# Contracting all 128 rows in the row product, with zeros copied over the last maximum

## The chip, the core and the metric

The kernel runs on one core of a Trainium2 chip. A core has five engines with their own instruction queues: TensorE (PE in the profile, its weight loads PEld) multiplies, VectorE (DVE) and ScalarE (ACT) work elementwise and can read and write PSUM, GpSimd (POOL) works elementwise on SBUF, SyncE (SP) issues the DMAs. The engines wait for each other by semaphores alone. The metric is the time of one execution on the device in microseconds (us), lower is better.

## The reference

The reference is one transformer layer with conditioning on 8 sequences of 512 tokens and width 512, all in float32. Cut to what is computed:

```python
cond = silu(c) @ wc.T + bc
sh1, sc1, g1, sh2, sc2, g2 = jnp.split(cond, 6, axis=-1)
h = _ln(x) * (1.0 + sc1) + sh1
x = x + g1 * _gqa_attn(h, wq, wk, wv, wo)     # 16 query heads of 32, 4 key heads
h = _ln(x) * (1.0 + sc2) + sh2
x = x + g2 * (gelu(h @ w1.T + b1) @ w2.T + b2)
```

In `_gqa_attn` each of the four key heads (a group g) serves four query heads (r = 0 to 3); scores are scaled by 1/sqrt(32) and go through a softmax over 512 keys.

## The kernel before

Products run with operands in float32r, each split into a high part and the rest, so that one product becomes three (high by high, high by low, low by high). In most of the kernel these are three matmuls that add up in PSUM. In the scores they are one matmul: the head has only 32 numbers, so the three pairs are stacked on 96 partitions. `k_stack[:, g, :]` has the high part of the keys on rows 0 to 31 and 32 to 63 and the low part on 64 to 95; `q_stack[:, g, r, :]` has the queries' high, low and high part there. SP makes these stacks by DMA from `k_part` and `q_part` (`stack_k`, L476, and `stack_q`, L481: twelve DMAs of 32 rows for each group, three for each r, which count on the semaphore `q_stacked[g % 2][r]`).

Attention goes through 8 sequences b, 4 groups g and 16 beats a group. In a beat TensorE makes one score product (`scores`, L1150: 128 keys by 512 queries, all 128 rows of both stacks contracted), one row product (`rows`, L1137) and, by a table (`FILL`), parts of the projections of this, the next and the last sequence. The row product serves the softmax's maximum. It makes scores with queries on the partitions, 128 queries by 512 keys, 16 of them for a group, and DVE takes each row's negated maximum (`row_max`, L898). When 16 are there, TensorE transposes them (`turn_max`), ACT and DVE split them into a high and a low row (`max_row`), and `stack_max` (L489) lays these two rows by DMA on partitions 96 and 97 of `q_stack[:, g]`. There `k_stack` is 1.0, set once by GpSimd, so that the score product subtracts the maximum by itself and ACT only takes exp (L741). Partitions 98 to 127 of `k_stack` are zero. The row product must not subtract anything; it contracts rows 0 to 95 only (`STACK` is 96, `SHIFT` 98).

The row products of a group run from beat 11 two groups ahead to the end of the group before; the stacks are laid ahead of that. SP's order is written out in `sequence` (L543): after the first score of group 1 it stacks Q3 (`stack_q(u, 3)`), then loads the gate and the residual of the last sequence (`load_resid(b - 1)`: L472 and L474), then the x of a sequence ahead, then a key stack, then the maximum of group 2. The other stacks are behind waits for the first score of groups 0, 2 and 3.

GpSimd adds up the probabilities of a group in three adds of 128x2048 (`add_probs`, L607), and after group 0 the first quarter of the residual of the last sequence (`add_resid`, L614), which waits for that load. TensorE makes the softmax's sums from the result (`sums`, L1173) in beat 5 of the group after, behind the packed value products (`values`, L1159, four heads side by side in the array). In `FRONT`, the order before the first sequence, r0 to r15 are the row products of the first group.

After the attention the MLP of all sequences runs, which the change doesn't touch.

Of the kernel before, what the change touches and what calls it, by code (L numbers as in the profile page):

```python
# [14 lines left out]
P = 128  # L15
B, N, D = 8, 512, 512
HKV, R, HD = 4, 4, 32
DFF = 2048
TT = N // P
# [8 lines left out]
STACK = 3 * HD  # L28
SHIFT = STACK + 2
# [276 lines left out]
def attention(nc, f32, f32r, ALU, ACT, AX, sb, ps, sem, as_f32, seq_dram, ident, cond_cols, bias_cols, neg_half, norm_bufs,  # L306
# [4 lines left out]
    with ExitStack() as st:  # L311
# [4 lines left out]
        k_stack = sb(st, "k_stack", [P, HKV, N], f32r)  # L316
        q_stack = sb(st, "q_stack", [P, HKV, R, N], f32r)
# [10 lines left out]
        row_bank = [ps(st, f"row_bank{i}", [P, N]) for i in range(2)]  # L328
# [22 lines left out]
        row_ready, row_taken = sem("row_ready"), sem("row_taken")  # L351
# [49 lines left out]
        STACKED = 3 * 16  # L401
# [32 lines left out]

            return b * (HKV * TT * R) + (g * TT + kt) * R

        def queries_stacked(b, g):
            return b * (HKV // 2 * STACKED) + (g // 2 + 1) * STACKED

        def rowed(b, g, has_next):  # L440

# [23 lines left out]
        def on_sync(sp):  # L465
            def load_x(src, b):
                sp.dma_start(xa[:, :, :], seq_dram(src, b)).then_inc(x_loaded, 16)

            def load_resid(b):
                if b > 0:  # L470
                    sp.wait_ge(x1_stored, b * 16)
                sp.dma_start(gate_now[:, :], gate_dram[bass.ds(b, 1), 0, :].partition_broadcast(P)  # L472
                             .rearrange("p a d -> p (a d)")).then_inc(gate_loaded, 16)
                sp.dma_start(resid[:, :, :], seq_dram(x, b)).then_inc(resid_loaded, 16)  # L474

            def stack_k(g):  # L476
                for row, part in ((0, 0), (1, 0), (2, 1)):
                    sp.dma_start(as_f32(k_stack[HD * row:HD * row + HD, g, :]),
                                 as_f32(k_part[part][HD * g:HD * g + HD, :])).then_inc(k_stacked[g], 16)

            def stack_q(u, g):  # L481

                sp.wait_ge(proj_taken["dve"], u.taken(f"Q{g}"))
                for r in range(R):
                    for row, part in ((0, 0), (1, 1), (2, 0)):
                        sp.dma_start(as_f32(q_stack[HD * row:HD * row + HD, g, r, :]),  # L486
                                     as_f32(q_part[g % 2][part][HD * r:HD * r + HD, :])).then_inc(q_stacked[g % 2][r], 16)

            def stack_max(b, g):  # L489
                sp.wait_ge(row_taken, row_no(b, g, ROWS) + 1)  # L490
                for part in range(2):
                    row = as_f32(q_stack[STACK + part:STACK + part + 1, g, :, :])
                    sp.dma_start(row.rearrange("o r n -> o (r n)"), as_f32(max_row[part][:, :])).then_inc(max_stacked, 16)

            def load_raw(name, w):
                sp.dma_start(raw[name], w.rearrange("(o p) i -> p o i", p=P)).then_inc(raw_loaded[name], 16)

            def load_part(i):
                load_raw(f"c{i}", wc[D * i:D * i + D, :])

            def load_bias(i):
                sp.dma_start(cond_rows[i], bc[D * i:D * i + D].rearrange("(a d) -> a d", a=1).partition_broadcast(B)
                             .rearrange("p a d -> p (a d)")).then_inc(bias_loaded[i], 16)

            def before():
                u = before_units()
                sp.dma_start(c_row, cond).then_inc(c_loaded, 16)
                load_part(0)
                load_bias(0)
                load_bias(1)  # L510
                load_part(1)
                load_x(x, 0)
                load_raw("k", wk)
                load_raw("v", wv)
                load_raw("q", wq)
                load_part(2)
                sp.wait_ge(w_turned, w_of("Wc0.3") + 1)
                load_raw("o", wo)
                load_bias(2)
                load_part(3)  # L520
                load_bias(3)
                load_part(4)
                load_bias(4)
                sp.wait_ge(w_turned, w_of("Wc1.3") + 1)
                load_part(5)
                load_bias(5)
                sp.dma_start(b1_rows[:, :], b1.rearrange("(j p) -> j p", p=P)).then_inc(b1_loaded, 16)
                sp.wait_ge(proj_ready, u.ready("T3"))
                load_x(x, 1)
                sp.wait_ge(proj_taken["dve"], u.taken("K"))  # L530
                stack_k(0)
                stack_q(u, 0)
                stack_k(1)
                stack_q(u, 1)
                stack_max(0, 0)
                stack_k(2)
                sp.wait_ge(part_biased, 6)
                for i, part in enumerate((2, 5)):
                    sp.dma_start(gate_dram[:, i, :], cond_rows[part]).then_inc(gates_stored, 16)
                sp.wait_ge(gates_stored, 32)  # L540
                sp.wait_ge(multiplied, len(products))

            def sequence(b, has_last, has_next, is_second_last=False):  # L543
                u = seq_units(b, has_last, has_next)
                if has_last:
                    sp.wait_ge(keys_scored, exps_no(b, 0, 0))
                stack_k(3)
                stack_q(seq_units(b - 1, b > 1, True) if has_last else before_units(), 2)
                stack_max(b, 1)
                sp.wait_ge(keys_scored, exps_no(b, 1, 0))  # L550
                stack_q(u, 3)
                if has_last:
                    load_resid(b - 1)
                if has_next:
                    sp.wait_ge(proj_ready, u.ready("T3"))
                    if is_second_last:
                        load_x(x1_dram, 0)
                    else:
                        load_x(x, b + 2)
                    sp.wait_ge(proj_taken["dve"], u.taken("K"))  # L560
                    stack_k(0)
                stack_max(b, 2)
                if has_next:
                    sp.wait_ge(keys_scored, exps_no(b, 2, 0))
                    stack_k(1)
                    stack_q(u, 0)
                stack_max(b, 3)
                if has_next:
                    sp.wait_ge(keys_scored, exps_no(b, 3, 0))
                    stack_k(2)  # L570
                    stack_q(u, 1)
                    stack_max(b + 1, 0)
                if has_last:
                    store_x1(sp, b - 1)

            def after(b):

                for g in range(HKV):
                    sp.wait_ge(k_stacked[g], b * STACKED + STACKED)
                    for i in range(2):  # L580
                        sp.wait_ge(q_stacked[i][g], queries_stacked(b, 2))
                load_resid(b)
                for j in range(RING):
                    load_weights(sp, j)

            before()
            sequence(0, False, True)
            for b in range(1, B - 2):
                sequence(b, True, True)
            sequence(B - 2, True, True, is_second_last=True)  # L590
            sequence(B - 1, True, False)
            after(B - 1)

        def on_gpsimd(pool):
# [66 lines left out]
        def on_scalar(act, weights_high):  # L661
# [44 lines left out]
            def q_high(b, g, u, is_first=False):  # L706
                act.wait_ge(proj_ready, u.ready(f"Q{g}"))
                if not (is_first and g < 2):
                    for r in range(R):
                        act.wait_ge(q_stacked[g % 2][r], queries_stacked(b, g) - STACKED)  # L710
                nc.scalar.activation(q_part[g % 2][0][:, :], proj_bank[u.bank(f"Q{g}")][:, :], ACT.Copy,
                                     scale=SCORE_SCALE).then_inc(q_hi, 1)

# [352 lines left out]
        def on_tensor(pe, turn_weights):  # L1066
# [61 lines left out]
            def rows(b, g, i):  # L1128

                if i == 0:  # L1130
                    pe.wait_ge(k_stacked[g], b * STACKED + STACKED)
                if i % TT == 0:
                    pe.wait_ge(q_stacked[g % 2][i // TT], queries_stacked(b, g))
                if not (isinstance(b, int) and b == 0 and g == 0 and i < 2):
                    pe.wait_ge(row_taken, row_no(b, g, i) - 1)
                r, qt = i // TT, i % TT
                nc.tensor.matmul(row_bank[(g + i) % 2][:, :], q_stack[0:STACK, g, r, qt * P:qt * P + P],  # L1137
                                 k_stack[0:STACK, g, :], start=True, stop=True).then_inc(row_ready, 1)

            def turn_max(b, g):  # L1140
                pe.wait_ge(row_taken, row_no(b, g, ROWS))
# [528 lines left out]
```

## Time and profile before

| what | value |
|---|---|
| median of 3 runs | 1463.69 us (1463.34 to 1464.05) |
| the profiled execution's own time | 1462.65 us |
| its span, first to last instruction | 1460.9 us |
| TensorE busy | 1433.4 us, 98% of the span |
| VectorE, ScalarE, GpSimd busy | 49%, 48%, 39% |
| row products L1137 | 512 of 96x512, 410 ns mean |
| score products L1150 | 512 of 128x512, 429 ns mean |
| DMA issues of L486 (stacks of queries) | 384 of 64 KB |

The profile is of one execution. Times in a timeline count from the first instruction. A matmul's end is modelled, and matmuls overlap, so the distance between two starts tells what one costs; a busy time doesn't. "Idle before" is the time in which the engine had nothing running ahead of the instruction, with what ended it. An entry with x12 is twelve instructions in a row, with the time from the start of the first to the end of the last.

### The profile page before, as it was taken

The numbers are of one execution on the slowest core, as the hardware profiler recorded it, in microseconds if no ns is written. First come the engines' busy times: TensorE is split into PE (matmuls) and PEld (weight loads), VectorE is DVE, ScalarE is ACT, GpSimd is POOL, SyncE is SP. The second block draws the span as 40 slices with busy tenths as digits, with TensorE's granted clock in tenths as the row PEclk, the third lists the DMA queues.
The fourth block names the chain that finished last, engine by engine and source line by source line (L and its number), as shares of the span: only waits on it lengthen the run. The fifth ranks groups of instructions, "written<-read, shape, count | busy, mean of one in ns | idle before, by whom it ended". The sixth has DMA issues, their size and how long they took to land.

```text
span 1460.9 us, 19071 instructions
## 1 busy us (share of the span) xinstructions
PE 1433.4 (98%) x7021; PEld 1042.0 (71%) x7021; DVE 708.7 (49%) x1205; ACT 708.2 (48%) x1274; POOL 569.4 (39%) x230
## 2 busy tenths in 40 slices
PE   7899999999999999999999999999999999999998
PEld 5655666656656665665588888888888888888887
DVE  6877777776867787677534321222212122131212
ACT  6376758575666758575644423333233332323321
POOL 2067587676868687675310210121201212012210
PEclk9999999999999999999999999999999999999999
DMA  8232322324232322322352210201102020020100
GB/s 301 67 83 56 107 59 83 104 84 116 78 105 55 106 82 82 112 85 59 124 151 80 72 66 1 93 0 52 41 0 93 0 70 23 0 93 0 65 1 29
DMA packets 68435, 105.15 MB, mean 72 GB/s; under 512 B 10552, under 2 KB 19784, under 8 KB 68368
## 3 DMA queue, kind: packets, MB, share of 16 engines
q1 hardware_dynamic: 68368, 104.27, 23.2%
q8 instruction: 40, 0.66, 0.2%
q14 instruction: 27, 0.22, 0.1%
HBM read 55.44 MB, written 16.81 MB: 49 GB/s over the span
## 4 chain that ended last, share of the span: by engine, by line
PE 90%; DVE 5%; ACT 1%; POOL 1%; issue 1%; DMA 1%; SPq 1%; DVEq 0%; ACTq 0%; POOLq 0%
PE up L1613 24%; PE acc L1625 24%; PE proj_bank L1082 14%; PE key_bank L1150 8%; PE pv_bank L1159 7%; PE row_bank L1137 7%; DVE neg_max L898 3%; PE sum_bank L1173 2%; POOL probs_sum L607 1%; PE turn L1599 1%; PE proj_bank L1092 1%; SPq L486 1%; PE key_bank L1193 0%; ACT probs L741 0%; PE turn L1379 0%
## 5 line engine op out<-in xcount | busy, mean ns | idle before, releaser
L898 DVE TENSOR_REDUCE neg_max<-row_bank 128x1 f32<-128x512 f32 x512 | 337.4, 684 | 141.0 <-PE row_bank L1137 136.7
L741 ACT ACTIVATE probs<-key_bank 128x512 f32<-128x512 f32 x512 | 299.8, 598 | 163.2 <-PE key_bank L1150 159.8
L1613 PE MATMUL up<-h,w_t 128*128 128x512 f32 x1536 | 369.9, 390 | 0.0
L1625 PE MATMUL acc<-w_t,hidden 128*128 128x512 f32 x1536 | 369.6, 390 | 0.0
L1625 PEld LDWEIGHTS acc<-w_t,hidden 128*128 128x128 f32 x1536 | 287.9, 188 | 59.3
L1613 PEld LDWEIGHTS up<-h,w_t 128*128 128x128 f32 x1536 | 286.9, 188 | 58.5
L1544 DVE TENSOR_TENSOR hidden<-up,hidden 128x512 fp32r<-128x512 f32 x128 | 88.5, 692 | 482.6 <-ACT hidden L1495 482.6
L1486 ACT ACTIVATE up<-up,bias_cols 128x512 f32<-128x512 f32 x128 | 84.8, 662 | 421.9 <-PE up L1613 421.9
L607 POOL TENSOR_TENSOR probs_sum<-probs_sum,probs 128x2048 f32<-128x2048 f32 x59 | 271.8, 4607 | 14.4 <-ACT probs L741 7.9
L1150 PE MATMUL key_bank<-q_stack,k_stack 128*128 128x512 f32 x512 | 217.8, 429 | 2.6 <-ACT probs L741 2.5
L1137 PE MATMUL row_bank<-k_stack,q_stack 96*128 96x512 f32 x512 | 204.4, 410 | 4.2 <-DVE neg_max L898 3.6
L1457 POOL TENSOR_TENSOR y<-y,resid 128x512 f32<-128x512 f32 x30 | 37.8, 1293 | 365.1 <-DVE y L1553 365.1
L607 POOL TENSOR_TENSOR probs_sum<-probs 128x2048 f32<-128x2048 f32 x31 | 142.4, 4595 | 90.2 <-ACT probs L741 90.2
L1150 PEld LDWEIGHTS key_bank<-q_stack,k_stack 128*128 128x128 f32 x512 | 96.4, 189 | 83.5 <-issue 49.2
L1137 PEld LDWEIGHTS row_bank<-k_stack,q_stack 96*128 96x128 f32 x512 | 96.7, 189 | 39.8 <-DVE neg_max L898 17.0
L1159 PE MATMUL pv_bank<-probs,v 128*32 128x512 f32 x1024 | 123.1, 598 | 0.0
L1082 PE MATMUL proj_bank<-h,wq_t 128*128 128x512 f32 x384 | 110.4, 401 | 0.0
L1082 PE MATMUL proj_bank<-wo_t,attn 128*128 128x512 f32 x336 | 94.0, 394 | 0.0
L1434 POOL TENSOR_TENSOR rstd<-var_eps,neg_half 128x4 f32<-128x4 f32 x7 | 7.1, 1018 | 213.2 <-DVE var_eps L1530 213.2
L1082 PEld LDWEIGHTS proj_bank<-h,wq_t 128*128 128x128 f32 x384 | 72.3, 190 | 21.0 <-issue 5.9
L1495 ACT ACTIVATE hidden<-up 128x512 fp32r<-128x512 f32 x128 | 76.7, 599 | 11.6
L614 POOL TENSOR_TENSOR resid<-resid,gated 128x512 f32<-128x512 f32 x32 | 40.7, 1286 | 99.0 <-DMA resid<-in_x_dram 69.1
(155 smaller groups left out, 1129.4 us busy)
## 6 DMA issues: line engine op xcount, KB each, us to landing
q_stack<-spare SPq DMA_DIRECT2D x384, 64.0 KB, 2.0
xa<-in_x_dram SPq DMA_DIRECT2D x8, 1024.0 KB, 9.6
resid<-in_x_dram SPq DMA_DIRECT2D x8, 1024.0 KB, 7.0
x_scratch<-resid SPq DMA_DIRECT2D x8, 1024.0 KB, 4.5
xa<-x_scratch SPq DMA_DIRECT2D x8, 1024.0 KB, 5.7
spare<-in_L_cond_w_dram SPq DMA_DIRECT2D x32, 256.0 KB, 3.0
resid<-x_scratch SPq DMA_DIRECT2D x8, 1024.0 KB, 6.6
out_dram<-y SPq DMA_DIRECT2D x7, 1024.0 KB, 4.2
```

Of the source, the lines that this page charges most:

```text
L607: nc.gpsimd.tensor_tensor(probs_sum[:, :, :], first_in[:, :, :], probs[kt][:, :, :], ALU.add).then_inc(added, 1)
L741: nc.scalar.activation(probs[kt][:, r, :], key_bank[r % 2][:, :], ACT.Exp).then_inc(exp_done, 1)
L898: nc.vector.tensor_reduce(out=neg_max[:, g % 2, i:i + 1], in_=row_bank[(g + i) % 2][:, :], op=ALU.max, axis=AX.X, negate=True).then_inc(ro ...
L1082: last = nc.tensor.matmul(bank, lhs(i, kt), rhs(j, kt), start=(kt == 0 and (i, j) == (0, 0)), stop=(kt == KD - 1 and (i, j) == (1, 0)))
L1137: nc.tensor.matmul(row_bank[(g + i) % 2][:, :], q_stack[0:STACK, g, r, qt * P:qt * P + P], k_stack[0:STACK, g, :], start=True, stop=True). ...
L1150: nc.tensor.matmul(key_bank[r % 2][:, :], k_stack[:, g, kt * P:kt * P + P], q_stack[:, g, r, :], start=True, stop=True).then_inc(keys_scor ...
L1159: last = nc.tensor.matmul(pv_bank[HD * r:HD * r + HD, :], v[:, kt, g * HD:g * HD + HD], probs[kt][:, r, :], start=(kt == 0), stop=(kt == T ...
L1486: nc.scalar.activation(up[j % 2][:, :], up[j % 2][:, :], ACT.Gelu, bias=bias_cols[:, j:j + 1]).then_inc(gelu_done, 1)
L1495: nc.scalar.activation(hidden[j % 2][0][:, :], up[j % 2][:, :], ACT.Copy).then_inc(hid_hi, 1)
L1544: nc.vector.tensor_tensor(hidden[j % 2][1][:, :], up[j % 2][:, :], as_f32(hidden[j % 2][0][:, :]), ALU.subtract).then_inc(hid_split, 1)
L1613: last = nc.tensor.matmul(up[j % 2][:, :], w1_t[i][:, kt, j * P:j * P + P], h[k][:, kt, :], start=(kt == 0 and n == 0), stop=(kt == KD - 1 ...
L1625: last = nc.tensor.matmul(acc[tt][:, :], hidden[j % 2][i][:, tt * P:tt * P + P], w2_t[k][:, j, :], start=(j == 0 and n == 0), stop=(j == N ...
```

## The change

The row product contracts all 128 rows of both stacks, as the score product does. Partitions 96 and 97 of `q_stack[:, g]` hold the maximum of the sequence before by then, so `stack_q` first copies two rows of zeros over them, from partitions 98 and 99 of `k_stack`: one more DMA for each stack, 16 KB in two rows of 8 KB, issued on SP ahead of the twelve copies of queries. It counts on the semaphore of r = 0, whose counts grow from 48 to 64 for a stack (`queries_stacked` takes r now). SP waits once for `consts_ready`, so that the zeros are there. The waits of ACT, of TensorE and the last ones of SP on these semaphores take the new counts.

```diff
-        def queries_stacked(b, g):
-            return b * (HKV // 2 * STACKED) + (g // 2 + 1) * STACKED
+        def queries_stacked(b, g, r):
+
+            each = STACKED + 16 if r == 0 else STACKED
+            return b * (HKV // 2 * each) + (g // 2 + 1) * each
...
             def stack_q(u, g):
 
                 sp.wait_ge(proj_taken["dve"], u.taken(f"Q{g}"))
+                sp.dma_start(as_f32(q_stack[STACK:SHIFT, g, :, :]).rearrange("o r n -> o (r n)"),
+                             as_f32(k_stack[SHIFT:SHIFT + 2, :, :]).rearrange("o g n -> o (g n)")).then_inc(q_stacked[g % 2][0], 16)
                 for r in range(R):
...
                 stack_k(0)
+                sp.wait_ge(consts_ready, 1)
                 stack_q(u, 0)
...
-                        sp.wait_ge(q_stacked[i][g], queries_stacked(b, 2))
+                        sp.wait_ge(q_stacked[i][g], queries_stacked(b, 2, g))
...
-                        act.wait_ge(q_stacked[g % 2][r], queries_stacked(b, g) - STACKED)
+                        act.wait_ge(q_stacked[g % 2][r], queries_stacked(b, g - 2, r))
...
-                    pe.wait_ge(q_stacked[g % 2][i // TT], queries_stacked(b, g))
+                    pe.wait_ge(q_stacked[g % 2][i // TT], queries_stacked(b, g, i // TT))
...
-                nc.tensor.matmul(row_bank[(g + i) % 2][:, :], q_stack[0:STACK, g, r, qt * P:qt * P + P],
-                                 k_stack[0:STACK, g, :], start=True, stop=True).then_inc(row_ready, 1)
+                nc.tensor.matmul(row_bank[(g + i) % 2][:, :], q_stack[:, g, r, qt * P:qt * P + P],
+                                 k_stack[:, g, :], start=True, stop=True).then_inc(row_ready, 1)
```

## Rows read from the trace of the kernel before

**Rows 1.** Page, costliest groups: weight loads; busy us, mean ns, idle before, releaser.

```profile
L1150 PEld LDWEIGHTS key_bank<-q_stack,k_stack 128*128 128x128 f32 x512 | 96.4, 189 | 83.5 <-issue 49.2
L1137 PEld LDWEIGHTS row_bank<-k_stack,q_stack 96*128 96x128 f32 x512 | 96.7, 189 | 39.8 <-DVE neg_max L898 17.0
```

**Rows 2.** TensorE's timeline (start us, us taken), sequence 3, group 3: an unbroken stretch's ends.

```profile
376.10 0.86 PE L1082 MATMUL proj_bank<-h,wq_t 128*128 128x512 f32 x3
...
381.46 0.40 PE L1137 MATMUL row_bank<-k_stack,q_stack 96*128 96x512 f32 x1
```

**Rows 3.** TensorE's timeline in the front: the first query projection and what follows.

```profile
36.58 2.96 PE L1082 MATMUL proj_bank<-h,wq_t 128*128 128x512 f32 x12
39.38 0.60 PE L1193 MATMUL key_bank<-ident,probs_sum 128*128 128x128 f32 x4
```

**Rows 4.** TensorE's timeline, sequence 3, group 2, beat 5.

```profile
361.11 0.40 PE L1137 MATMUL row_bank<-k_stack,q_stack 96*128 96x512 f32 x1
361.44 1.92 PE L1159 MATMUL pv_bank<-probs,v 128*32 128x512 f32 x16
363.18 1.04 PE L1173 MATMUL sum_bank<-probs_sum,ones 128*32 128x512 f32 x8
```

**Rows 5.** Timeline of SP's DMA issues, sequence 3, group 1.

```profile
332.00 8.15 SPq L486 DMA_DIRECT2D q_stack<-spare  x12
...
340.82 0.47 SPq L474 DMA_DIRECT2D resid<-in_x_dram  x1
```

**Rows 6.** GpSimd's timeline, sequence 3, groups 1 and 2.

```profile
347.57 1.30 POOL L614 TENSOR_TENSOR resid<-resid,gated 128x512 f32<-128x512 f32 x1 [9.12 <-DMA resid<-in_x_dram]
...
353.55 9.36 POOL L607 TENSOR_TENSOR probs_sum<-probs_sum,probs 128x2048 f32<-128x2048 f32 x2
```

**Rows 7.** Timelines of GpSimd and TensorE: last adds and sums in sequences 1, 4, 6.

```profile
188.04 9.36 POOL L607 TENSOR_TENSOR probs_sum<-probs_sum,probs 128x2048 f32<-128x2048 f32 x2
...
197.46 1.06 PE L1173 MATMUL sum_bank<-probs_sum,ones 128*32 128x512 f32 x8
...
435.94 9.34 POOL L607 TENSOR_TENSOR probs_sum<-probs_sum,probs 128x2048 f32<-128x2048 f32 x2
...
445.98 1.04 PE L1173 MATMUL sum_bank<-probs_sum,ones 128*32 128x512 f32 x8
...
602.20 9.37 POOL L607 TENSOR_TENSOR probs_sum<-probs_sum,probs 128x2048 f32<-128x2048 f32 x2
...
611.90 1.04 PE L1173 MATMUL sum_bank<-probs_sum,ones 128*32 128x512 f32 x8
```

**Rows 8.** Chain of waits, sequence 7, from 660 us (start us, us, what).

```profile
662.99 0.53 SPq L486
...
669.26 1.65 SPq L486
...
675.96 0.69 DVE gated L948
```

**Rows 9.** Timeline of SP's DMA issues in the front: two stores of 8 rows.

```profile
69.55 0.65 SPq L539 DMA_DIRECT2D gate_scratch<-gated  x2
```

**Rows 10.** Timelines of SP and TensorE in the front, around the first row products.

```profile
40.93 7.49 SPq L486 DMA_DIRECT2D q_stack<-spare  x12
...
44.31 0.70 PE L1137 MATMUL row_bank<-k_stack,q_stack 96*128 96x512 f32 x2
...
46.61 1.09 PE L1137 MATMUL row_bank<-k_stack,q_stack 96*128 96x512 f32 x2 [0.47 <-DVE neg_max L898]
```

**Rows 11.** Page, DMA issues: count, KB each, median us from issue to landing.

```profile
q_stack<-spare SPq DMA_DIRECT2D x384, 64.0 KB, 2.0
```

**Rows 12.** Timelines of SP and TensorE, sequence 7: the stack of Q2 and its row product.

```profile
645.71 8.18 SPq L486 DMA_DIRECT2D q_stack<-spare  x12
...
657.15 0.40 PE L1137 MATMUL row_bank<-k_stack,q_stack 96*128 96x512 f32 x1
```

**Rows 13.** Waits of SP's queue: us in total, times, longest us.

```profile
SPq L493 <- DVE max_row L903: 188.6, 31, 18.2
```

## What I expected, and why

> **What bounds the kernel now.** I read the page first, then TensorE's timeline, then what TensorE waits for, and last the queue that the change lengthens. The page has TensorE busy for 98% of the span, so a change counts in two ways only: by what a matmul of its own costs, and by what it makes TensorE wait for.
>
> The weight loads of the row product (96 rows) and of the score (128 rows) last the same, 189 ns each over 512 instructions [rows 1]. A busy time on TensorE is modelled and overlaps its neighbour, so I go by starts. In group 3 of sequence 3 there is a stretch in which nothing waits: 24 matmuls, six of them row products and six scores, start between 376.10 and 381.46 us, which is 5.36 us over 23 steps or 233.0 ns each [rows 2]. Twelve query projections, all of 128 rows with no row product among them, run from 36.58 to 39.38 us, 233.3 ns each [rows 3]. A real change of the array's shape can be seen: from a row product to the packed value product (128*32) the step is 361.44 - 361.11 = 0.33 us in place of 0.23 [rows 4]. Between 96 and 128 contracted rows no such step appears.
>
> What TensorE does wait for, once in a sequence, hangs on the SP queue. In sequence 3 SP stacks Q3 with twelve issues from 332.00 and only then issues the load of resid at 340.82 [rows 5]. GpSimd has been idle for 9.12 us when that load has landed and add_resid starts at 347.57; then come its three sums of probabilities, the last two as one piece of 9.36 us from 353.55, so they end at 362.91 [rows 6]. TensorE's sums (L1173), which need the last of these, start at 363.18 [rows 4], 0.27 us later. The same chain stands in sequences 1 to 6. The gap between GpSimd's end and TensorE's start is 0.06 in sequence 1 (197.40 to 197.46), 0.70 in sequence 4 (445.28 to 445.98), 0.33 in sequence 6 (611.57 to 611.90) [rows 7]; sequence 5 is as 1, sequence 2 as 6. Where it is 0.06 TensorE has stalled already, so the cover is the gap less 0.06: 0, 0.27, 0.21, 0.64, 0 and 0.27 us for sequences 1 to 6. In sequence 7 the chain of waits goes straight through the queue: the issues of L486 from 662.99 on, the last one long (1.65), then the gate's load, DVE's gated product at 675.96, and from there row maxima and row products [rows 8]. There the cover is nothing.
>
> **The change part by part.** *128 rows in place of 96 in 512 row products.* Step and load are equal in the rows above, so I take 0. The two stretches are read to 0.01 us over 23 and 12 steps, so a step may be off by about 1 ns; with two steps that touch each row product the bound is 512 x 2 x 1 ns, or 1.0 us either way. Row maxima on DVE read the same 128x512 bank as before.
>
> The Trainium skill, "TensorEngine Tiling (Array Packing)", section Key Properties, says that changing the tiling mode drains TensorE; if 96 contracted rows were a mode of their own, it would speak for this change. The trace shows that price at the packed products and none at 96 rows; the sum goes by the trace, and what the rule would give is the first rival.
>
> *One copy of zeros for each of 32 stacks.* It is issued on SP ahead of the twelve copies of queries, so everything behind it in that queue moves by its issue time, call it D. The trace has no two-row copy. Twelve copies of 32 rows take 7.49 us, 0.62 each [rows 10]; the nearest in shape, two stores of 8 rows, take 0.65 together, 0.33 each [rows 9]. I take D = 0.33, as it is the nearer to two rows. The bounds are 0 (an issue can't give time back) and 0.63, the price of a query copy [rows 10]; long issues occur too, the one of 1.65 above [rows 8].
>
> Where D is covered and where not:
> - First stack, in front. The row product r0 starts at 44.31, right when the third of the copies issued from 40.93 has landed (a copy takes 2.0 us from issue to landing [rows 11]: 40.93 + 2 x 0.62 + 2.0 = 44.17); it moves by D to about 44.65. The third row product starts at 46.61 after 0.47 us idle behind DVE's maxima [rows 10], and that idle time takes the shift. Cost 0, at most 0.3 if the shift is 0.63.
> - Stacks in steady work. The tightest is Q2 of sequence 7: twelve issues from 645.71, of which the first three carry r = 0, and the row product that needs them starts at 657.15 [rows 12]. The third is issued at some 646.95 and landed 2.0 us later, so 8 us are left. The same semaphore now waits for the zeros too, 16 KB in two rows, which were issued first. Cost 0.
> - The waits that move with it: ACT's wait before it overwrites q_part asks for the same landings through changed counts, and consts_ready was given by GpSimd long before 40 us. Cost 0.
> - Score and maximum: stack_max comes to its wait on DVE's max_low early, 31 times out of 32 and 188.6 us in total, 6 us each [rows 13], so an issue more ahead of it is hidden.
> - Resid and gate behind stack_q(u, 3), sequences 1 to 7. Here nothing hides D beyond the cover above. What waits behind it is POOL's add_resid, then add_probs, then TensorE's sums; in sequence 7 DVE's gate.
>
> So TensorE loses, by sequence: 0.33, 0.06, 0.12, 0, 0.33, 0.06 and 0.33, together 1.23 us, say 1.2. At D = 0.63 it is 0.63 + 0.36 + 0.42 + 0 + 0.63 + 0.36 + 0.63 = 3.0. At D = 0 it is 0. TensorE has hardly an idle moment afterwards in which to regain it.
>
> The profiled execution took 1462.65 us, so the sum is 1462.65 + 0 + 1.2 = 1463.85. That execution lies 1.04 below the median of 1463.69, so on the median's footing I forecast **1464.9**.
>
> **The rivals.** *Faster: the row shape does cost.* If entering the packed product from 96 rows, rather than the packing, made the step of 0.33, all 64 blocks of value products would each give back 0.10 us: 6.4 us, 1457.3. For it: in the two blocks I compare, a row product always stands ahead of the block. Against it: equal loads [rows 1] and equal steps between 96 and 128 rows [rows 2, 3]. Chance 0.08.
>
> *Nothing to be seen.* The issue is so short, or ACT's and DVE's slack later in the group takes the stall so fully, that nothing is left: 1463.7. For it: the gap of 0.70 in sequence 4, which hides all of it [rows 7]. Against it: the stalls of sequences 1 and 5 and the chain of sequence 7 [rows 7, 8] show no cover. Chance 0.20.
>
> *Slower: the zeros cost SP as much as a copy of queries, or more.* The place is the same, the queue ahead of resid and gate. It decides from D = 0.62, where the loss passes 2.9 us. With D = 0.63 it gives 1463.7 + 3.0 = 1466.7; with an issue of the long kind, D = 1.2, it is 1.2 + 0.93 + 0.99 + 0.56 + 1.2 + 0.93 + 1.2 = 7.0, or 1470.7. For it: copies from SBUF to SBUF take 0.62 whatever their order [rows 10], and long issues occur [rows 8]. Against it: half as long an issue for 8 rows [rows 9]. Chance 0.18.
>
> **How the numbers follow.** The forecast itself has 0.54. From about 0.2% on, that is 2.9 us, a measurement of this kernel can tell a change from none. Faster than 1460.8 is the first rival: 0.08. Within 2.9 us are the forecast and the second rival: 0.54 + 0.20 = 0.74. Slower than 1466.6 is the third: 0.18. The low end is 1463.7 less 1.0 for the row product and 0.4 for the spread of the runs: 1462.3. The high end is 1463.7 + 3.0 + 1.0 + 0.3 = 1468.0, which takes in the lower half of the slow rival. Left out are the fast rival and that rival's upper half, some 0.17.
>
> **What would show it.** In the profile after, the row product's weight load should still be 189 ns, and stretches without waits should step by 233 ns. If steps fall near the row products or ahead of the packed ones, the first rival holds. The zeros' issue should last about 0.3 us on SP, and the resid load should start that much later after the first L486 issue of its group. TensorE's sums after group 1 should stand 0.06 behind GpSimd's last add in most sequences. If the issue lasts 0.6 and the total still doesn't move, my account of the cover is wrong; if the sums follow GpSimd no closer than now, D isn't what counts.

## The result, and the profile after

The changed kernel took 1465.93 us (median of 11 runs, 1464.13 to 1469.78; the longest at a mean granted TensorE clock of 0.948, the others at 0.995 to 0.998), the kernel before beside it on the same chip 1462.92 (11 runs, 1460.87 to 1464.05). The ratio is 1.0021, with an interval from 1.0012 to 1.003: 3.0 us slower, right at the 0.2% that I had named as the border between "the same" and "slower". I had forecast 1464.9, in a range of 1462.3 to 1468.0, so the time lies well inside it, but the shift is two and a half times the 1.2 us that I had summed up. The profiled execution took 1464.93 us, with a span of 1463.0 (before: 1462.65 and 1460.9).

Lines in the code have moved by 5: the row product is L1142 now, the score L1155, the softmax's sums L1178, GpSimd's adds L612 and L619. The zeros are issued in L486, the queries in L490, the gate and the residual in L474 and L476.

From the page of after: busy times, the shares of the chain that ended last, and the weight loads of score and row product.

```profile
PE 1432.3 (98%) x7021; PEld 1039.7 (71%) x7021; DVE 708.7 (48%) x1205; ACT 707.9 (48%) x1274; POOL 569.9 (39%) x230
...
PE 84%; DVE 5%; POOL 3%; SPq 3%; DMA 2%; ACT 2%; issue 1%; DVEq 0%; ACTq 0%; POOLq 0%
...
L1155 PEld LDWEIGHTS key_bank<-q_stack,k_stack 128*128 128x128 f32 x512 | 96.2, 188 | 83.8 <-issue 49.2
L1142 PEld LDWEIGHTS row_bank<-k_stack,q_stack 128*128 128x128 f32 x512 | 96.3, 188 | 43.2 <-DVE neg_max L903 19.5
```

In the chain before, TensorE had 90% and SP's queue, GpSimd and the DMAs 1% each. Now TensorE has 84%, and the three together 8%: more of the end hangs on the queue that the change lengthens. The weight loads of the two forms are still equal, as in [rows 1].

The place is SP's queue in group 1. First its timeline in sequence 2 of the kernel before (start us, us taken), then the same stretch of after:

```profile
249.16 7.49 SPq L486 DMA_DIRECT2D q_stack<-spare  x12
...
257.32 0.47 SPq L474 DMA_DIRECT2D resid<-in_x_dram  x1
```

```profile
249.59 0.63 SPq L486 DMA_DIRECT2D q_stack<-k_stack  x1
250.26 7.50 SPq L490 DMA_DIRECT2D q_stack<-spare  x12
257.80 0.58 SPq L474 DMA_DIRECT2D gate_now<-gate_scratch  x1
258.43 0.47 SPq L476 DMA_DIRECT2D resid<-in_x_dram  x1
```

From the first issue of the stack to the residual's load it was 257.32 - 249.16 = 8.16 us; it is 258.43 - 249.59 = 8.84. The copy of zeros pushes the queue by 0.68 us. The median of its 32 issues is 0.61 us, and some 0.04 lie between two issues. I had taken 0.33.

Who waits for that, in the same sequence of after (timelines of DVE, GpSimd and TensorE; in brackets the idle time and what ended it):

```profile
263.33 0.69 DVE L953 TENSOR_TENSOR gated<-proj_bank,gate_now 128x512 f32<-128x512 f32 x1 [0.69 <-DMA gate_now<-gate_scratch]
...
266.49 1.30 POOL L619 TENSOR_TENSOR resid<-resid,gated 128x512 f32<-128x512 f32 x1 [10.49 <-DMA resid<-in_x_dram]
272.48 9.36 POOL L612 TENSOR_TENSOR probs_sum<-probs_sum,probs 128x2048 f32<-128x2048 f32 x2
...
279.72 1.92 PE L1164 MATMUL pv_bank<-probs,v 128*32 128x512 f32 x16
281.90 1.06 PE L1178 MATMUL sum_bank<-probs_sum,ones 128*32 128x512 f32 x8 [0.26 <-POOL probs_sum L612]
```

GpSimd ends at 272.48 + 9.36 = 281.84 and TensorE's sums start 0.06 later, with a stall of 0.26: that is the chain of my prediction. The first line is not in it. DVE, too, stands still in this sequence, for the gate, which is loaded just ahead of the residual. In the chain of waits after, this is the path of sequence 2 from 257.80 on: gate, gated product, row maximum, row product (start us, us, what):

```profile
257.80 5.43 DMA gate_now<-gate_scratch
...
263.33 0.69 DVE gated L953
...
264.68 0.50 PE row_bank L1142
```

The waits on the two loads, first of before, then of after (us in total, times, longest us):

```profile
PEld sum_bank L1173 <- POOL probs_sum L607: 3.8, 7, 1.0
DVE gated L948 <- DMA gate_now<-gate_scratch: 1.7, 1, 1.7
```

```profile
PEld sum_bank L1178 <- POOL probs_sum L612: 5.6, 7, 1.2
DVE gated L953 <- DMA gate_now<-gate_scratch: 4.0, 5, 1.4
PE sum_bank L1178 <- POOL probs_sum L612: 0.6, 2, 0.3
```

How much six sequences take is read from TensorE's timeline, from the first score of sequence 1 to that of sequence 7. Before, then after:

```profile
146.60 0.48 PE L1150 MATMUL key_bank<-q_stack,k_stack 128*128 128x512 f32 x1
...
644.01 0.47 PE L1150 MATMUL key_bank<-q_stack,k_stack 128*128 128x512 f32 x1
```

```profile
145.93 0.47 PE L1155 MATMUL key_bank<-q_stack,k_stack 128*128 128x512 f32 x1
...
646.57 0.47 PE L1155 MATMUL key_bank<-q_stack,k_stack 128*128 128x512 f32 x1
```

That is 497.41 and 500.64 us. So the spans differ like this: the part up to sequence 1 is 0.67 shorter, sequences 1 to 6 are 3.23 longer, what follows is some 0.4 shorter, together 2.1. The loss is in sequences in which the stack of Q3 stands ahead of loads. Sequence 7 is one of these too, but in this pair of executions it shows no loss: in the kernel before, one query copy took 1.65 us there [rows 8], so that the gate's load was issued 8.80 us after the first score of group 1 (662.16 to 670.96), against 8.72 in the changed kernel (664.66 to 673.38).

### The profile page after: what moved, and what is told of

The parts are those of the page before. It is cut to its first block, busy times and chain, and to the rows that moved or that the text cites. A ratio compares the mean times of both kernels' runs of the same rounds, so it can differ in the third digit from the quotient of the medians.

```text
span 1463.0 us, 19104 instructions
## 1 busy us (share of the span) xinstructions
PE 1432.3 (98%) x7021; PEld 1039.7 (71%) x7021; DVE 708.7 (48%) x1205; ACT 707.9 (48%) x1274; POOL 569.9 (39%) x230
## 3 DMA queue, kind: packets, MB, share of 16 engines
q1 hardware_dynamic: 68496, 104.79, 23.5%
## 4 chain that ended last, share of the span: by engine, by line
PE 84%; DVE 5%; POOL 3%; SPq 3%; DMA 2%; ACT 2%; issue 1%; DVEq 0%; ACTq 0%; POOLq 0%
PE up L1618 24%; PE acc L1630 24%; PE proj_bank L1087 12%; PE key_bank L1155 7%; PE pv_bank L1164 6%; PE row_bank L1142 6%; SPq L490 3%; POOL probs_sum L612 3%; DVE neg_max L903 2%; PE sum_bank L1178 2%; DMA gate_now<-gate_scratch 1%; PE turn L1604 1%; ACT probs L746 1%; PE proj_bank L1097 1%; PE key_bank L1198 0%
## 5 line engine op out<-in xcount | busy, mean ns | idle before, releaser
L612 POOL TENSOR_TENSOR probs_sum<-probs_sum,probs 128x2048 f32<-128x2048 f32 x59 | 272.2, 4613 | 14.2 <-ACT probs L746 7.7
L1155 PE MATMUL key_bank<-q_stack,k_stack 128*128 128x512 f32 x512 | 217.4, 428 | 2.7 <-ACT probs L746 2.5
L1142 PE MATMUL row_bank<-k_stack,q_stack 128*128 128x512 f32 x512 | 203.9, 409 | 6.5 <-DVE neg_max L903 5.3
L612 POOL TENSOR_TENSOR probs_sum<-probs 128x2048 f32<-128x2048 f32 x31 | 142.6, 4600 | 88.4 <-ACT probs L746 88.4
L1155 PEld LDWEIGHTS key_bank<-q_stack,k_stack 128*128 128x128 f32 x512 | 96.2, 188 | 83.8 <-issue 49.2
L1142 PEld LDWEIGHTS row_bank<-k_stack,q_stack 128*128 128x128 f32 x512 | 96.3, 188 | 43.2 <-DVE neg_max L903 19.5
L619 POOL TENSOR_TENSOR resid<-resid,gated 128x512 f32<-128x512 f32 x32 | 40.8, 1286 | 103.3 <-DMA resid<-in_x_dram 73.4
```

The lines of the kernel that those rows point to most:

```text
L612: nc.gpsimd.tensor_tensor(probs_sum[:, :, :], first_in[:, :, :], probs[kt][:, :, :], ALU.add).then_inc(added, 1)
L1142: nc.tensor.matmul(row_bank[(g + i) % 2][:, :], q_stack[:, g, r, qt * P:qt * P + P], k_stack[:, g, :], start=True, stop=True).then_inc(row ...
L1155: nc.tensor.matmul(key_bank[r % 2][:, :], k_stack[:, g, kt * P:kt * P + P], q_stack[:, g, r, :], start=True, stop=True).then_inc(keys_scor ...
```

## Experiments

Each kernel ran beside the kernel before on the same chip, which took 1463.05 us for e1 to e4, 1462.92 for e5 to e7 and 1463.66 for e8. A shift in us is the difference of the two medians. The ratio is estimated from the same runs and isn't the quotient of the medians: for e2 it gives 1.6 us in place of 2.2, for e1 3.1 in place of 3.5, for e3 4.5 in place of 4.1. "D" is, as in the prediction, the time by which the zeros' issue delays what stands behind it.

### The copy without the 128 rows (e1_copy_only)

```diff
-  ... q_stack[:, g, r, qt * P:qt * P + P], k_stack[:, g, :], ...
+  ... q_stack[0:STACK, g, r, qt * P:qt * P + P], k_stack[0:STACK, g, :], ...
```

> The copy of zeros and all its counts as in the changed kernel, but the row product contracts rows 0 to 95 as before. Queue theory (the loss is the copy's issue on SP, 0.67 us ahead of the gate and resid loads in sequences 1 to 7, and the row product's shape is worth 0 to 2 us in favour of 128 rows): +3 to +5 us against the kernel before, the resid load 8.8 us after group 1's first score (8.1 before), sums 0.05 us behind GpSimd's last add in most of the sequences 1 to 6. Shape theory (128 rows cost time on TensorE, the copy is hidden): within 1 us of the kernel before. Unwaited steps from score to row product: 233.6 ns if the 2 ns seen in the changed kernel belong to the shape, 232 if they belong to the execution.

Measured: 1466.51 us, ratio 1.0021 (1.0012 to 1.003). SP's timeline in sequence 2:

```profile
248.43 0.63 SPq L486 DMA_DIRECT2D q_stack<-k_stack  x1
...
257.27 0.47 SPq L476 DMA_DIRECT2D resid<-in_x_dram  x1
```

The load comes 8.84 us after the first issue, as in the changed kernel, and the loss is there in full: 3.5 us. The copy alone makes the kernel slower; the 128 rows do not. The six sequences take 501.55 us here (144.94 to 646.49), 0.91 more than with 128 rows. That was the first hint that the row shape is worth something.

### The zeros issued before the wait (e2_zeros_early)

For Q3 only, the copy of zeros goes ahead of the wait on the first score of group 1, into time in which SP's queue is idle.

```diff
                 stack_max(b, 1)
+                clear_max(3)
                 sp.wait_ge(keys_scored, exps_no(b, 1, 0))
-                stack_q(u, 3)
+                stack_q(u, 3, cleared=True)
```

> The changed kernel, but for Q3 alone the copy of zeros is issued before SP's wait for group 1's first score, in time that SP idles in, so that the queue ahead of the gate and resid loads is as long as before the change. Queue theory: the resid load is back at 8.1 us, the sums' gaps at 0.06 to 0.7, and the time is that of the kernel before or up to 2 us less (what 128 rows give). Shape theory: +3 us stay. A third, that the copy of zeros hurts in front or at the other three stacks: some of the +3 us stay, with row products that wait for a landing.

Measured: 1460.8 us, ratio 0.9989 (0.998 to 0.9998). SP's timeline in sequence 2:

```profile
244.79 0.62 SPq L484 DMA_DIRECT2D q_stack<-k_stack  x1
...
247.84 7.51 SPq L494 DMA_DIRECT2D q_stack<-spare  x12
...
256.02 0.46 SPq L476 DMA_DIRECT2D resid<-in_x_dram  x1
```

The zeros' issue costs 0.62 us as before, but SP has more than 2 us to spare there. The load comes 8.18 us after the first query copy, as in the kernel before (8.16), the loss is gone, and the kernel is 2.2 us faster than before. What the copy costs is its place ahead of these loads alone.

### The loads ahead of the stack (e3_loads_first)

```diff
                 sp.wait_ge(keys_scored, exps_no(b, 1, 0))
-                stack_q(u, 3)
                 if has_last:
                     load_resid(b - 1)
+                stack_q(u, 3)
```

> The changed kernel, with the gate and resid loads issued ahead of the stack of Q3 in sequences 1 to 7, so that the whole stack leaves their queue. Queue theory: all waits on these two loads go, DVE's gate products (4.0 us) and TensorE's sums behind GpSimd (6.2 us); the time falls 3 to 6 us below the changed kernel, 1 to 3 us below the kernel before, which had some of these waits too. Shape theory: at most the 2 to 3 us that the kernel before waited there, so still above it or level.

Measured: 1458.92 us, ratio 0.9969 (0.9957 to 0.9981), the lowest median of all runs here and faster than both kernels. It is 7.0 us below the changed kernel and 4.1 below the kernel before, more than the 3 to 6 and 1 to 3 that I had expected. GpSimd's first add in sequence 2, and the first scores of sequences 1 and 7:

```profile
261.85 1.29 POOL L619 TENSOR_TENSOR resid<-resid,gated 128x512 f32<-128x512 f32 x1 [7.36 <-DVE gated L953]
```

```profile
145.84 0.47 PE L1155 MATMUL key_bank<-q_stack,k_stack 128*128 128x512 f32 x1
...
641.77 0.47 PE L1155 MATMUL key_bank<-q_stack,k_stack 128*128 128x512 f32 x1
```

GpSimd waits for DVE's product now and not for a load, and TensorE's sums stand 1.56 us behind GpSimd's last add: neither reader waits for the queue any more. Six sequences take 495.93 us, 4.71 less than in the changed kernel, and the sequences differ by at most 0.07 us among themselves.

### The same order in the kernel before (e4_before_loads_first)

The edit is that of the last experiment, made in the kernel before.

> The kernel before, with the gate and resid loads ahead of the stack of Q3, nothing else. Queue theory: 1 to 3 us below the kernel before (the stalls of sequences 1, 5 and 7), and 0 to 2 us above the changed kernel with the same move, which has only the row product's shape and a hidden copy more. If 128 rows cost time, it is below that kernel by that cost.

Measured: 1459.96 us, ratio 0.9979 (0.997 to 0.9989).

```profile
146.18 0.47 PE L1150 MATMUL key_bank<-q_stack,k_stack 128*128 128x512 f32 x1
...
643.17 0.47 PE L1150 MATMUL key_bank<-q_stack,k_stack 128*128 128x512 f32 x1
```

The kernel before had lost to the same queue: its own order cost it some 3.1 us. By the two profiles this was not an even loss. Of the 2.8 us between their spans (1460.9 and 1458.1), 0.4 fall on sequences 1 to 6 (497.41 to 496.99) and 1.9 on what follows the first score of sequence 7, where DVE had waited 1.7 us for the gate behind the long issue of [rows 8]; the other 0.4 lie ahead of sequence 1, where no such load is issued. Six sequences take 496.99 us, 1.06 more than with the change in the same order. That is 0.18 us a sequence in favour of the changed kernel, once no load is late.

### 96 rows with the copy, no load late (e8_loads_first_96)

The edits of e1 and e3 together. It differs from e3 in the row product's shape alone.

> The changed kernel with the loads of gate and residual ahead of Q3's stack, and the row product cut back to 96 rows: the zeros are still copied, nothing is read from them. Against the same kernel with 128 rows only the row product's shape differs, in an order of SP in which no load is late. If 96 rows cost 2.6 ns more a matmul (the 0.17 us a sequence seen between the kernel before and the changed one with this order), a sequence takes 82.8 us here against 82.66, and the time is about 1460 us against 1458.9. If the shape costs nothing and that 0.17 came from elsewhere, the zeros' place or the counts for example, a sequence stays at 82.66 and the time at 1458.9.

Measured: 1459.43 us, ratio 0.9971 (0.9961 to 0.9981).

```profile
146.27 0.48 PE L1155 MATMUL key_bank<-q_stack,k_stack 128*128 128x512 f32 x1
...
643.23 0.47 PE L1155 MATMUL key_bank<-q_stack,k_stack 128*128 128x512 f32 x1
```

Six sequences take 496.96 us, to 0.03 what the kernel before takes in this order, and 1.03 more than e3. So the copy costs nothing here, and the shape makes the difference: 1.03 us over 6 x 64 row products is 2.7 ns each, or 1.4 us over all 512. Two other profiles in which no sequence loses to the loads agree: 495.97 us with 128 rows (e5, 145.28 to 641.25) and 496.99 with 96 (e4). The steps of TensorE show it too: over sequences 1 to 6 the median from the start of a row product to that of a projection behind it is 237 ns with 96 rows (e4, e8) and 233 with 128 (e3, e5), and from a score to a row product 236 to 237 against 235. So it rests on four profiled executions; the medians (1459.43 and 1458.92, each beside its own runs of the kernel before) lie the same way, but their intervals overlap.

### The gate's load alone ahead of the stack (e5_gate_first)

The gate's load is split from the residual's and issued ahead of `stack_q(u, 3)`; the residual's stays behind it.

```diff
+                if has_last:
+                    load_gate(b - 1)
                 stack_q(u, 3)
                 if has_last:
-                    load_resid(b - 1)
+                    load_resid(b - 1, gate_is_loaded=True)
```

> The changed kernel, with the gate load alone ahead of the stack of Q3; the resid load stays behind it, with as many issues ahead as in the changed kernel. If the loss runs over two readers of that queue, DVE's gate product in group 1 and, by GpSimd's adds, TensorE's sums in group 2, and the later of the two decides in each sequence, the sums keep nearly all of it: DVE's waits for the gate go to 0, the waits of the sums grow, and the time falls only by 0.3 to 1.5 us below the changed kernel. If the gate is the reader that counts, the time falls by 3 us or more, to that of the kernel before or below.

Measured: 1459.12 us, ratio 0.997 (0.9959 to 0.9982). SP's timeline in sequence 2:

```profile
247.55 0.35 SPq L474 DMA_DIRECT2D gate_now<-gate_scratch  x1
247.94 0.63 SPq L492 DMA_DIRECT2D q_stack<-k_stack  x1
...
256.16 0.58 SPq L482 DMA_DIRECT2D resid<-in_x_dram  x1
```

Nearly everything goes, as in e3. By its time this is the second case of the expectation, "the gate is the reader that counts". But that case took the residual to come as late as in the changed kernel, and it doesn't: the time from the issue of the residual's load to its landing (least, median, longest), first in the kernel before, then here.

```profile
DMA to landing us min/median/max: 6.7/7.0/7.2
```

```profile
DMA to landing us min/median/max: 5.2/5.5/6.9
```

With no gate load just ahead of it, the residual lands 1.5 us sooner after its issue. (Of the eight loads here, seven took 5.2 to 5.7 us; the one of 6.9 is the last, behind the attention, which again has the gate's load just ahead.) So GpSimd gets the residual sooner than in the kernel before, although it is issued 8.58 us after the first score of group 1 in sequence 2, against 8.12 there. So this run doesn't tell the two readers apart, as I had meant it to: moving the gate relieves both.

### Two copies in place of one (e6_two_copies)

For Q3 a second copy of zeros is issued behind the first, onto two rows that are zero already.

```diff
+                if g == 3:
+                    sp.dma_start(as_f32(q_stack[SHIFT:SHIFT + 2, g, :, :]) ..., as_f32(k_stack[SHIFT:SHIFT + 2, :, :]) ...).then_inc(q_stacked[g % 2][0], 16)
```

> The changed kernel, with a second copy of two rows of zeros (onto partitions 98 and 99 of the queries, where the keys are zero) ahead of the stack of Q3 alone. The queue theory has the load 0.63 us later again, 9.4 us after the first score, a shift of 1.30 in all. With the covers of the kernel before (the smaller of the gate's and the sums', 0, 0.28, 0, 0.45, 0, 0.27 and 0 us) each sequence loses 1.30 less its cover, 8.1 us in all against 3.7 at a shift of 0.67: 4.4 us over the changed kernel, 3 to 5.5 with what the waits jitter. If the loss is not on this queue, no more than 1 us.

Measured: 1470.49 us, ratio 1.0051 (1.0038 to 1.0065). SP's timeline in sequence 2, and DVE's wait for the gate:

```profile
249.77 0.63 SPq L487 DMA_DIRECT2D q_stack<-k_stack  x1
250.44 0.60 SPq L490 DMA_DIRECT2D q_stack<-k_stack  x1
...
259.25 0.47 SPq L477 DMA_DIRECT2D resid<-in_x_dram  x1
```

```profile
DVE gated L957 <- DMA gate_now<-gate_scratch: 9.2, 7, 2.4
```

One issue more in seven sequences costs 4.6 us, 0.65 for each: all of it is paid, and DVE now waits for the gate in all seven. No cover is left beyond the first copy.

### The zeros from DRAM (e7_zeros_from_dram)

The same two rows are read from a DRAM tensor that is filled once in the front.

```diff
-                             as_f32(k_stack[SHIFT:SHIFT + 2, :, :]) ...).then_inc(q_stacked[g % 2][0], 16)
+                             zero_dram).then_inc(q_stacked[g % 2][0], 16)
```

> The changed kernel, with the zeros copied from a DRAM tensor that is written once in the front, in place of rows of k_stack: the same two rows, the same place in the queue. It measures what an issue's price goes by. If by the memories at its ends (stores to DRAM took 0.33 us, copies within SBUF 0.62 with 32 rows and 0.61 with two), the issue takes 0.3 to 0.45 us, the load stands 8.5 us after the first score, and the time lies 1 to 2 us below the changed kernel. If every issue in this place takes 0.6 us, nothing changes.

Measured: 1462.81 us, ratio 0.9999 (0.999 to 1.0008). SP's timeline in sequence 2:

```profile
248.28 0.23 SPq L488 DMA_DIRECT2D q_stack<-zero_scratch  x1
248.55 7.49 SPq L492 DMA_DIRECT2D q_stack<-spare  x12
...
256.72 0.46 SPq L478 DMA_DIRECT2D resid<-in_x_dram  x1
```

The issue of the same bytes into the same rows takes 0.23 us from DRAM and 0.63 from SBUF, here and ahead of Q3's stack in the other sequences. The number of packets is the same (the page counts 68496 on SP's queue in the changed kernel and 68500 here, with the one store that fills the DRAM tensor), so the transfer isn't cut into fewer pieces. The load comes 8.44 us after the first issue, so D is 0.28, and nothing is left of the loss: the time is 3.1 us below the changed kernel, where I had expected 1 to 2. This is nearly the D that I had forecast, and the time that I had forecast for it less what the row shape gives back. What stands just ahead in the queue matters as well: at the 15 stacks whose zeros are issued 0.04 us behind a key copy, the issue from DRAM takes 0.43 to 0.44 us (once 0.82), and that from SBUF 0.60 to 0.61 in the changed kernel.

## Why the prediction was right or wrong

*The direction and the place: right.* The loss comes through SP's queue in group 1, ahead of the two loads; e2 and e3 take it away by moving issues and nothing else, and e6 makes it larger by one issue more. The front, the other stacks and the maximum's rows were costed at nothing, and so it came: the part up to sequence 1 didn't grow. TensorE's first row product in the front starts 0.21 later than before (44.31 [rows 10], now 44.52). The third was at 46.61 behind 0.47 us of idle time [rows 10]; now it starts at 46.20 and has no idle time ahead of it:

```profile
44.52 0.70 PE L1142 MATMUL row_bank<-k_stack,q_stack 128*128 128x512 f32 x2 [0.65 <-DMA q_stack<-spare]
...
46.20 0.98 PE L1142 MATMUL row_bank<-k_stack,q_stack 128*128 128x512 f32 x2
```

*D, the term that was mis-sized.* I took 0.33 from two stores of 8 rows [rows 9], "the nearest in shape", over the 0.62 of a query copy [rows 10]. Measured: 0.68. I had looked at the number of rows, where the stores are nearer. But the stores go from SBUF to DRAM, and the zeros, like the query copies, go from SBUF to SBUF. From SBUF to SBUF an issue took 0.61 for 2 rows and 0.59 (median) for 32; in this place it is the memory at the ends that sets it, as e7 shows with the rows held fixed. (The one store of the same two rows from SBUF to DRAM in e7 took 0.28.) The trace of the kernel before had a nearer row than either, which I overlooked: the copies of the maximum, each 8 KB from SBUF onto one row of the same stack. Their issues (least, median, longest in ns):

```profile
L493 SPq DMA_DIRECT2D q_stack<-max_row x64: 503/554/620, 65.8 to 698.7; - x64
```

My slower rival, "the zeros cost SP as much as a query copy", was what happened on the queue. I had argued against it with the row that misled me, and given it 0.18.

*The readers, one of which I missed.* I gave the gate as a reader in sequence 7 only, because only there the chain ran through it [rows 8]. In the kernel before, DVE's product starts 0.26, 0.95, 0.09, 0.54, 0.32 and 0.93 us after the gate's landing in sequences 1 to 6, and 0.09 is what it takes when DVE is already waiting. So there was cover of its own, 0.17, 0.86, 0, 0.45, 0.23 and 0.84 us, and in sequences 3 and 4 less than on GpSimd's chain. What a sequence can hide is the smaller of the two: 0, 0.28, 0, 0.45, 0 and 0.27 us, and 0 in sequence 7. The traces fit this, but no run separates the two readers: without the gate's cover the sum for the change would be lower by 0.4 us only.

*The row shape, which I set at nothing.* I had compared two stretches to 0.01 us [rows 2, 3] and allowed 1.0 us either way. The gain is 1.4 us, somewhat beyond that. With the same composition as in [rows 2], 24 matmuls of which six are row products and six scores, a stretch of after runs from

```profile
377.84 0.86 PE L1087 MATMUL proj_bank<-h,wq_t 128*128 128x512 f32 x3
...
383.18 0.39 PE L1142 MATMUL row_bank<-k_stack,q_stack 128*128 128x512 f32 x1
```

so 5.34 us in place of 5.36, 232.2 ns a step in place of 233.0. One stretch can't show 3 ns; e8 against e3 does, over 384 row products (and e4 against e5).

With these three corrections the sum is, for each kernel in which the loads stand behind the stack, seven times D less the cover, and less 1.4 where the row product has 128 rows:

| kernel | D | queue | row shape | sum | measured |
|---|---|---|---|---|---|
| zeros early (e2) | 0.02 | 0.1 | -1.4 | -1.3 | -2.2 |
| zeros from DRAM (e7) | 0.28 | 1.1 | -1.4 | -0.3 | -0.1 |
| the change | 0.68 | 3.8 | -1.4 | 2.4 | 3.0 |
| copy only (e1) | 0.68 | 3.8 | 0 | 3.8 | 3.5 |
| two copies (e6) | 1.32 | 8.2 | -1.4 | 6.8 | 7.6 |

(For the change: 0.68 + 0.40 + 0.68 + 0.23 + 0.68 + 0.41 + 0.68 = 3.8.) The sums follow the measured shifts within 0.9 us; an interval of one of these ratios is about 1.3 us to either side (2.0 for e6). So the nearness of the forecast of 1464.9 was in part luck, by two errors that partly cancelled: the queue cost three times what I had put down, and the row shape gave a third of it back.

*The faster rival: fallen.* It had the packed products pay for 96 rows ahead of them. The Trainium skill, "TensorEngine Tiling (Array Packing)", section Key Properties, says that a change of the tiling mode drains TensorE. The step from a row product into the packed value product was 0.33 us from 96 rows [rows 4]; from 128 rows it is

```profile
362.82 0.39 PE L1142 MATMUL row_bank<-k_stack,q_stack 128*128 128x512 f32 x1
363.14 1.92 PE L1164 MATMUL pv_bank<-probs,v 128*32 128x512 f32 x16
```

0.32 us. Over the 48 such steps of sequences 1 to 6 the medians are 0.329 and 0.326. By the trace, whatever that step costs belongs to the packing and not to the 96 rows; the rule gives no gain here.

*What I said would show it.* Steps of 233 ns and equal weight loads: so (232.2 and 188). The issue at 0.3: no, 0.61. The issue at 0.6 with a total that doesn't move: no, it moved. Sums 0.06 behind GpSimd in most sequences: so in 1, 2, 3 and 6 (0.05 to 0.06); in sequence 5 the gap is 0.18 and in sequence 4 0.19 (GpSimd ends at 447.64, the sums start at 447.83), so there TensorE wasn't waiting for GpSimd; DVE had stood still 0.12 us for the gate before.

**Still open.** Why a row product of 96 rows costs 2.7 ns more than one of 128 isn't known; the runs show that it does. Of the 3.23 us that sequences 1 to 6 lost in the one profiled execution, 1.13 fell on the first and 1.08 on the second, where my sum has 0.5 and 0.2. In sequence 2 GpSimd's add started 8.06 us after the load's issue in place of 7.29 before, so there the load itself was 0.77 later; why, the traces don't show. In sequence 1 it is the queue: one of the twelve query copies took 1.50 us there, where one took 1.04 in the kernel before. SP's timeline in sequence 1, before and after:

```profile
166.21 7.96 SPq L486 DMA_DIRECT2D q_stack<-spare  x12
```

```profile
166.21 8.41 SPq L490 DMA_DIRECT2D q_stack<-spare  x12
```

So the residual's load came 9.71 us after the first score of group 1 in place of 8.59, a shift of 1.12 with no cover. With that, sequence 1 comes to 0.95 by my sum. Both kernels have one such long issue in Q3's stack in sequences 1, 3, 5 and 7 and none in 2, 4 and 6, and its length differs: 1.04, 1.24, 1.09 and 1.65 us before, 1.50, 0.94, 0.95 and 1.16 after. What makes these issues long isn't known. e2 is 0.9 faster than its sum (0.3 by its ratio), and whether that is more than scatter can't be told. One part of the scatter is in TensorE's clock. In the profiles of the kernels before and after, e4, e6 and e8 the granted clock was at the lower of its two levels for 3.4 us near 71 to 75 us (before: 0.50, that is 1.2 GHz, from 71.94 to 75.35, after TensorE had been busy for 10.0 of the 11.9 us ahead of it at the full clock; it was busy throughout until the clock rose). In those of e1, e2, e3, e5 and e7 it was at full clock there, and sequence 0 took 74.2 to 74.4 us in place of 75.8 to 75.9. Sequences 1 to 6, which I compare, lie behind that.

## What to carry to other kernels

A DMA put into a queue is charged to every reader of everything behind it, and a reader that isn't waiting now may have only a few tenths of a microsecond to spare; so measure the slack of each, not only that of the one on the chain. The price of an issue is to be taken from a row with the same memories at both ends, before the number of rows is looked at. And where a small load with a long chain behind it stands after a bulk of twelve copies, put it ahead of them: that was worth as much here (3.1 us in the kernel before) as the change lost.

## What the runs showed of the hardware

- Issues on SP ahead of Q3's stack: two rows of 8 KB took 0.62 to 0.63 us from SBUF to SBUF (the changed kernel) and 0.23 from DRAM to SBUF (e7). Right behind a key copy the same took 0.60 and 0.43. The copies of 32 rows from SBUF to SBUF took 0.59 (median).
- An issue also goes by what stands ahead of it: the gate's load took 0.34 to 0.37 us as the first of its group (e3, e5) and 0.58 behind the stack (before, after).
- Some issues of query copies are long: 12 of 384 took 0.8 to 1.65 us in the kernel before, in place of 0.59. In Q3's stack there was one in each of the sequences 1, 3, 5 and 7 and none in 2, 4 and 6, before and after.
- The residual's load of 1 MB landed 7.0 us after its issue with the gate's broadcast load issued 0.63 us ahead of it, and 5.5 us after it when the gate's load had been issued 8.6 to 9.8 us ahead (medians of 8; in e5 one of the 8 had the gate's load just ahead and took 6.9).
- A row product that contracts 96 rows cost 2.7 ns more than one of 128 rows with the same 512 columns (mean over 384 in e8 against e3), while their weight loads took 189 and 188 ns.
